# Small matrix products as four 64x64 tiles, in a graph network whose time is TensorE's

### Which function is being tuned?

```python
def reference(x, adj, W1, W2, b2, W3, b3):
    # mean: A x over the row sum of A, at least 1
    deg = jnp.clip(jnp.sum(adj, axis=2, keepdims=True), 1.0, None)
    x = _layernorm(x + jnp.matmul(adj / deg, x))
    # linear
    x = _layernorm(x + jnp.einsum('bnf,of->bno', jnp.einsum('bnm,bmf->bnf', adj, x), W1))
    # Chebyshev polynomial of L = I - D A D with d = rowsum ** -0.5, orders 0 to 3
    d = jnp.sum(adj, axis=-1) ** (-0.5)
    L = eye - d[:, :, None] * adj * d[:, None, :]
    polys = [eye, L]
    for _ in range(2, 4):
        polys.append(2.0 * jnp.matmul(L, polys[-1]) - polys[-2])
    prop = jnp.einsum('kbnm,bmc->kbnc', jnp.stack(polys), x)
    x = _layernorm(x + jnp.einsum('kbnc,kcd->bnd', prop, W2[:, 0]) + b2)
    # convolution
    hidden = jnp.einsum('blf,fo->blo', x, W3)
    x = _layernorm(x + jnp.einsum('bij,bjo->bio', adj, hidden) + b3)
    return x
```

### What was edited?

1. A fold no longer uses 128 rows of the array: each of its products has 64 rows by 64 columns of weights and 64 moving columns, and the four tiles of the array take turns (`fold_term`). LINEAR, CONV, MEAN from pair 3 on, CHEB0, CHEB1 and the transposition of x/d (`turn_x`) all go this way, with a piece of the identity as weights where only a transposition is wanted. The two graphs' results lie in two banks.
2. The transposed powers are kept (`x_t`, `power_t`), and one fold of CHEB2 adds four terms in PSUM, with residual and bias in the weights. `mix`, the stacking copies, the copy of the sum and VectorE's residual step of CHEB2 are gone; ScalarE squares and VectorE normalises CHEB2's result out of PSUM.
3. SECTIONS has another order, 21 sections for 20, with at most five such passes of 64x64 tiles in a row; where a section ends in CHEB2, its first three terms stand ahead of the wait for the last copy.
4. There are three tiles of y for two, outputs are stored from z, and the weights other than W1 are loaded later, by another queue.

```diff
+    ([(CHEB0, 0), (LINEAR, 3)], [(CHEB0, 0), ("x", 0), (LINEAR, 3)], [((CHEB0, 0), (LINEAR, 3)), (("x", 0),)]),
...
-    ([(CHEB1, 2), (CHEB2, 0), (CHEB1, 3)], [[(CHEB1, 2), (CHEB1, 3), (CHEB2, 0)]]),
-    ([(CHEB2, 1), (CHEB2, 2)], [[(CHEB2, 1), (CHEB2, 2)]]),
-    ([(CHEB2, 3), (CONV, 0)], [[(CONV, 0), (CHEB2, 3)]]),
+    ([(CHEB1, 2), (CHEB2, 0)], [(CHEB1, 2), (CHEB2, 0)], [((CHEB1, 2),), ((CHEB2, 0),)]),
+    ([(CHEB1, 3), (CHEB2, 1)], [(CHEB1, 3), (CHEB2, 1)], [((CHEB1, 3),), ((CHEB2, 1),)]),
+    ([(CONV, 0), (CHEB2, 2)], [(CONV, 0), (CHEB2, 2)], [((CONV, 0),), ((CHEB2, 2),)]),
+    ([(MEAN, 4), (CHEB2, 3)], [(MEAN, 4), (CHEB2, 3)], [((MEAN, 4),), ((CHEB2, 3),)]),
+    ([(MEAN, 5), (CONV, 1)], [(MEAN, 5)], [((MEAN, 5),)]),
+    ([(MEAN, 6), (CONV, 2)], [(MEAN, 6), (CONV, 1)], [((MEAN, 6), (CONV, 1))]),
...
+        def banks_of(use):
+            unit = unit_of(use)
+            both = two_banks[(len(SINGLES) // 2 + UNITS.index(unit)) % PAIRS_OF_BANKS]
+            own = slice(unit.index(use) * nodes // 2, (unit.index(use) + 1) * nodes // 2)
+            return both[:, :].rearrange("p (b c) -> p b c", b=2)[:, :, own]
...
             def turn_x(q):
...
                 for t in range(tiles):
-                    last = nc.tensor.transpose(bank_of(use)[:, t * P:(t + 1) * P],
-                                               x_over_d[q % SLOTS][:, 2 * t:2 * t + 2, :], ident[:, :])
+                    for g in range(2):
+                        for h in range(2):
+                            half = graph_rows(h)
+                            last = nc.tensor.matmul(banks_of(use)[graph_rows(g), h, t * feat:(t + 1) * feat],
+                                                    x_over_d[q % SLOTS][half, 2 * t + g, :], ident[half, half],
+                                                    start=True, stop=True)
...
+            def fold_term(use, rows_t, weight, row_tiles, first, final):
+                for t in row_tiles:
+                    for h in range(2):
+                        for g in range(2):
+                            n = t * P + h * feat
+                            last = nc.tensor.matmul(
+                                banks_of(use)[h * feat:(h + 1) * feat, g, t * feat:(t + 1) * feat],
+                                rows_t[graph_rows(g), n:n + feat], weight(graph_rows(g)),
+                                start=first and t == row_tiles[0], stop=final and t == row_tiles[-1],
+                                skip_group_check=True)
+                return last
...
+            def fold(s, q):
+                use = (s, q)
+                all_tiles = range(tiles)
                 if s == CHEB2:
+                    wait_banks(pe, use)
+                    pe.wait_ge(x_copied, X_USES.index(("x", q)) + 1)
+                    pe.wait_ge(powers_weighed, 5)
+                    for k, rows_t in enumerate((x_t[q % SLOTS], rows_t_of(CHEB0, q), rows_t_of(CHEB1, q))):
+                        fold_term(use, rows_t, lambda own: w_power[own, k, :], all_tiles, k == 0, False)
+                    pe.wait_ge(pt_copied, product_count(s, q))
+                    last = fold_term(use, rows_t_of(s, q), lambda own: w_power[own, 3, :], all_tiles, False, True)
...
-            def stack(use):
...
-            def copy_sum(q):
...
             def add_residual(s, q):
-                if s == CHEB2:
-                    nc.vector.tensor_tensor(graphs_of(y[q % 2]), own, by_graph(d, q), ALU.mult).then_inc(part_done, 1)
...
             def normalise(s, q):
+                if s == CHEB2:
+                    nc.vector.tensor_tensor(graphs_of(xf[k]), graphs_in((s, q)), by_graph(rstd, q), ALU.mult)\
+                        .then_inc(norm_done, 1)
+                    return
```

More of the change, by code:

```diff
@@ L13 @@
 A_BUFS = 3
-LAST_SLOTS = 3
 RING = 6
+PAIRS_OF_BANKS = RING // 2
 ROWS_T = 3
+Y_BUFS = 3
 MEAN, LINEAR, CHEB0, CHEB1, CHEB2, CONV = range(6)
-STAGES = (MEAN, LINEAR, CHEB0, CHEB1, CHEB2, CONV)
 NORMS = (MEAN, LINEAR, CHEB2, CONV)
@@ L34 @@
[L34 to L45, removed]
+    ([(LINEAR, 0), (MEAN, 3)], [(LINEAR, 0), (MEAN, 3)], [((LINEAR, 0), (MEAN, 3))]),
+    ([(LINEAR, 1), (LINEAR, 2)], [(LINEAR, 1), (LINEAR, 2)], [((LINEAR, 1), (LINEAR, 2))]),
+    ([(CHEB0, 0), (LINEAR, 3)], [(CHEB0, 0), ("x", 0), (LINEAR, 3)], [((CHEB0, 0), (LINEAR, 3)), (("x", 0),)]),
@@ new lines @@
+    ([(CHEB0, 1), (CHEB0, 2)], [(CHEB0, 1), ("x", 1), ("x", 2), (CHEB0, 2)],
+     [((CHEB0, 1), (CHEB0, 2)), (("x", 1), ("x", 2))]),
+    ([(CHEB0, 3), (CHEB1, 0), (CHEB1, 1)], [(CHEB0, 3), (CHEB1, 0), ("x", 3), (CHEB1, 1)],
+     [((CHEB0, 3), (CHEB1, 0)), (("x", 3),), ((CHEB1, 1),)]),
+    ([(CHEB1, 2), (CHEB2, 0)], [(CHEB1, 2), (CHEB2, 0)], [((CHEB1, 2),), ((CHEB2, 0),)]),
+    ([(CHEB1, 3), (CHEB2, 1)], [(CHEB1, 3), (CHEB2, 1)], [((CHEB1, 3),), ((CHEB2, 1),)]),
+    ([(CONV, 0), (CHEB2, 2)], [(CONV, 0), (CHEB2, 2)], [((CONV, 0),), ((CHEB2, 2),)]),
@@ new lines @@
+    ([(MEAN, 4), (CHEB2, 3)], [(MEAN, 4), (CHEB2, 3)], [((MEAN, 4),), ((CHEB2, 3),)]),
+    ([(MEAN, 5), (CONV, 1)], [(MEAN, 5)], [((MEAN, 5),)]),
+    ([(MEAN, 6), (CONV, 2)], [(MEAN, 6), (CONV, 1)], [((MEAN, 6), (CONV, 1))]),
+    ([(MEAN, 7), (CONV, 3)], [(MEAN, 7), (CONV, 2)], [((MEAN, 7), (CONV, 2))]),
+    ([(LINEAR, 4), (LINEAR, 5)], [(LINEAR, 4), (CONV, 3), (LINEAR, 5)], [((LINEAR, 4), (LINEAR, 5)), ((CONV, 3),)]),
+    ([(LINEAR, 6), (LINEAR, 7)], [(LINEAR, 6), (LINEAR, 7)], [((LINEAR, 6), (LINEAR, 7))]),
@@ new lines @@
+    ([(CHEB0, 4), (CHEB0, 5)], [(CHEB0, 4), ("x", 4), ("x", 5), (CHEB0, 5)],
+     [((CHEB0, 4), (CHEB0, 5)), (("x", 4), ("x", 5))]),
+    ([(CHEB0, 6), (CHEB0, 7), (CHEB1, 4)], [(CHEB0, 6), (CHEB0, 7), ("x", 6), ("x", 7), (CHEB1, 4)],
+     [((CHEB0, 6), (CHEB0, 7)), (("x", 6), ("x", 7)), ((CHEB1, 4),)]),
+    ([(CHEB1, 5), (CHEB2, 4)], [(CHEB1, 5), (CHEB2, 4)], [((CHEB1, 5),), ((CHEB2, 4),)]),
+    ([(CHEB1, 6), (CHEB2, 5)], [(CHEB1, 6), (CHEB2, 5)], [((CHEB1, 6),), ((CHEB2, 5),)]),
+    ([(CHEB1, 7), (CHEB2, 6)], [(CHEB1, 7), (CHEB2, 6)], [((CHEB1, 7),), ((CHEB2, 6),)]),
@@ L46 @@
+    ([(CONV, 4), (CHEB2, 7)], [(CONV, 4), (CHEB2, 7)], [((CONV, 4),), ((CHEB2, 7),)]),
+    ([(CONV, 5), (CONV, 6)], [(CONV, 5), (CONV, 6)], [((CONV, 5), (CONV, 6))]),
 ]
 LAST = (CONV, 7)
[L48 to L55, removed]
+PRODUCTS = FIRST + [step for products, _, _ in SECTIONS for step in products] + [LAST]
@@ L56, with folds_of @@
+def folds_of(uses):
+    return [use for use in uses if use[0] != "x"]
+FOLDED = FIRST + [step for _, uses, _ in SECTIONS for step in folds_of(uses)] + [LAST]
 NORM_STEPS = [step for step in FOLDED if step[0] in NORMS]
-PART_STEPS = [step for step in FOLDED if step[0] in (MEAN, CHEB2)]
-BIAS_STEPS = [step for step in FOLDED if step[0] in (LINEAR, CHEB2)]
+Y_STEPS = [step for step in NORM_STEPS if step[0] != CHEB2]
 POWER_STEPS = [step for step in FOLDED if step[0] in (CHEB0, CHEB1)]
 LINEAR_STEPS = [step for step in FOLDED if step[0] == LINEAR]
-COPIED_STEPS = [step for step in PRODUCTS if step[0] != CHEB2]
@@ L64 @@
[L64 to L68, removed]
+CHEB2_STEPS = [step for step in FOLDED if step[0] == CHEB2]
+X_USES = [use for _, uses, _ in SECTIONS for use in uses if use[0] == "x"]
+PASSING = [step for step in PRODUCTS if step[0] not in (CHEB0, CHEB1)]
@@ L74 @@
 IN_HALVES = 48
-JOBS_IN = [0, 1, 3, 5, 8, 7, 0, 2, 3, 3] + [0] * 10
+JOBS_IN = [0, 1, 3, 5, 8, 5, 2, 2, 2, 2, 2] + [0] * 10
 JOBS = [list(range(FIRST_LATER + sum(JOBS_IN[:k]), FIRST_LATER + sum(JOBS_IN[:k + 1]))) for k in range(len(SECTIONS))]
 CENTRE_IN = {4: 4, 5: 5, 6: 6, 7: 7}
[L80 to L96, removed]
+SINGLES = [("job", job) for job in range(8)]
+for q, use in enumerate(FIRST):
+    SINGLES += [("job", job) for job in range(8 * q + 8, 8 * q + 11)]
+    SINGLES += [("w1", 0)] if q == 1 else []
+    SINGLES += [use] + [("job", job) for job in range(8 * q + 11, min(8 * q + 16, EARLY))]
+HALVES = [("half", 0), ("half", 1)]
+USES = SINGLES + [use for _, uses, _ in SECTIONS for use in uses] + HALVES
+UNITS = [unit for _, _, units in SECTIONS for unit in units] + [(half,) for half in HALVES]
 def resnorm_kernel(nc, x, adj, w1, w2, b2, w3, b3, out):
@@ L142, in resnorm_kernel @@
         z = [sb(f"z{k}", [P, rows, feat]) for k in range(SLOTS)]
-        residual_of = {LINEAR: xf, CHEB2: xf, CONV: z}
-        y = [sb(f"y{k}", [P, rows, feat]) for k in range(2)]
-        square = [sb(f"square{k}", [P, rows, feat + 1]) for k in range(2)]
+        residual_of = {LINEAR: xf, CONV: z}
+        y = [sb(f"y{k}", [P, rows, feat]) for k in range(Y_BUFS)]
+        square = [sb(f"square{k}", [P, rows, feat + 1]) for k in range(Y_BUFS)]
         pt_sb = [sb(f"pt_sb{k}", [P, nodes]) for k in range(ROWS_T)]
-        first_two = [[sb(f"first_two{k}_{g}", [P, nodes]) for g in range(2)] for k in range(SLOTS)]
-        last_two = [[sb(f"last_two{k}_{g}", [P, nodes]) for g in range(2)] for k in range(LAST_SLOTS)]
+        x_t = [sb(f"x_t{k}", [P, nodes]) for k in range(SLOTS)]
```

(264 more changed lines are left out.)

341 lines of the change are left out of this document (147 added, 194 removed).

### What does the profiler show before the change?

One profiled execution on the slowest core, in us unless ns is written; L12 is line 12 of the kernel. 1 busy time (PEld: TensorE's weight loads), 2 busy tenths in 40 slices (PEclk: granted clock), 3 DMA queues, 4 the chain that ended last, 5 costly groups with the idle time before them and its releaser, 6 DMA issues.

```text
span 245.5 us, 3636 instructions
## 1 busy us (share of the span) xinstructions
PE 236.3 (96%) x1331; PEld 109.3 (45%) x1331; DVE 146.0 (59%) x263; ACT 101.4 (41%) x176; POOL 108.4 (44%) x98
## 2 busy tenths in 40 slices
PE   7999999999999999999999999999999999999990
PEld 7674554355343534334344344444534334334370
DVE  0475985887690845886797886667411105175564
ACT  2553525231691923733322221322593735542241
POOL 1425184599740000418528438699600002245653
PEclk9999999999999999999999999999999999999999
DMA  7999999600047588570011011000000000000004
GB/s 258 394 330 326 245 211 215 121 0 0 3 104 144 140 193 192 110 152 0 0 47 43 0 43 40 6 0 0 3 0 1 3 0 0 0 3 0 21 24 130
DMA packets 38882, 21.48 MB, mean 88 GB/s; under 512 B 18512, under 2 KB 37008, under 8 KB 38864
## 3 DMA queue, kind: packets, MB, share of 16 engines
q1 hardware_dynamic: 37776, 20.59, 33.4%
q0 software_dynamic: 256, 0.26, 0.7%
q10 hardware_dynamic: 832, 0.39, 0.6%
HBM read 19.14 MB, written 2.10 MB: 86 GB/s over the span
## 4 chain that ended last, share of the span: by engine, by line
PE 90%; DMA 6%; ACT 1%; SPq 1%; POOL 1%; DVE 0%; POOLq 0%; issue 0%
PE pt L543 66%; DMA a_rows<-in_adj_dram 6%; PE ring L550 5%; PE ring L564 3%; PE ring L606 3%; PE ring L602 3%; PE ring L498 3%; PE ring L559 3%; PE ring L574 2%; PE pt L640 1%; PE ring L510 1%; POOL rstd L1089 1%; ACT pt_sb L710 0%; POOLq L124 0%; SPq L441 0%; SPq L429 0%
## 5 line engine op out<-in xcount | busy, mean ns | idle before, releaser
L1035 POOL TENSOR_TENSOR rstd<-var_eps,minus_half 128x8 f32<-128x8 f32 x31 | 50.5, 1642 | 116.2 <-DVE var_eps L873 116.2
L543 PE MATMUL pt<-at,z 128*64 128x512 f32 x384 | 84.9, 595 | 0.0
L543 PE MATMUL pt<-at,xf 128*64 128x512 f32 x240 | 53.9, 595 | 0.0
L543 PEld LDWEIGHTS pt<-at,z 128*64 128x64 f32 x384 | 26.9, 137 | 49.8 <-issue 49.7
L688 ACT ACTIVATE pt_sb<-pt 128x512 f32<-128x512 f32 x39 | 23.2, 596 | 61.8 <-PE pt L543 61.4
L881 DVE TENSOR_TENSOR xf<-y,rstd 128x512 f32<-128x512 f32 x31 | 26.0, 838 | 26.9 <-POOL rstd L1035 26.9
L714 ACT ACTIVATE square<-y 128x512 f32<-128x512 f32 x31 | 19.5, 633 | 45.1 <-DVE y L868 33.9
L891 DVE TENSOR_TENSOR z<-ring,inv_sum 128x512 f32<-128x512 f32 x16 | 10.4, 683 | 34.4 <-PE ring L550 34.4
L543 PEld LDWEIGHTS pt<-at,xf 128*64 128x64 f32 x240 | 16.8, 137 | 30.5 <-issue 30.3
L543 PE MATMUL pt<-at,centred 128*64 128x512 f32 x128 | 29.0, 595 | 0.0
L825 DVE STREAM_TRANSPOSE at<-a_rows 128x512 f32<-128x512 f32 x36 | 23.0, 686 | 2.8 <-DMA a_rows<-in_adj_dram 2.8
(11 more groups left out here) (83 smaller groups left out, 222.2 us busy)
## 6 DMA issues: line engine op xcount, KB each, us to landing
a_rows<-in_adj_dram SPq DMA_DIRECT2D x5, 1024.0 KB, 9.2
a_rows<-in_adj_dram SPq DMA_DIRECT2D x20, 256.0 KB, 6.5
a_rows<-in_adj_dram SPq DMA_DIRECT2D x32, 128.0 KB, 3.4
a_rows<-in_adj_dram SPq DMA_DIRECT2D x4, 512.0 KB, 4.7
centred<-in_x_dram SPq DMA_DIRECT2D x11, 128.0 KB, 4.4
out_dram<-xf SPq DMA_DIRECT2D x7, 128.0 KB, 1.9
centred<-in_x_dram SPq DMA_DIRECT2D x20, 32.0 KB, 3.3
out_dram<-xf SPq DMA_DIRECT2D x20, 32.0 KB, 1.7
```

Source lines behind the costliest of these rows:

```text
L543: last = nc.tensor.matmul(pt[n % 2][g * feat:(g + 1) * feat, :], source[:, g * tiles + c, :], at[q % AT_SLOTS][:, g, c, :], start=(c == 0) ...
L1035: nc.gpsimd.tensor_tensor(cols_of(rstd, q), cols_of(var_eps, q), minus_half[:, :], ALU.pow)\
```

### How fast was the old version?

| what | before |
|---|---|
| time, median of 3 runs | 246.98 us |
| the profiled execution | 247.28 us, span 245.5 us |
| TensorE matmuls busy | 236.3 us, 96% of the span, 1331 instructions |
| VectorE, ScalarE, GpSimd busy | 146.0, 101.4, 108.4 us |
| TensorE's share of the chain that ended last | 90% |
| TensorE's granted clock, 40 slices | 9 tenths or more in every slice |

### What did the forecast say?

The prediction took TensorE, its matmuls busy for 96% of the span, to bound the kernel wherever the change acts. It summed 246.98 - 10 (folds) - 1.5 (ended waits) + 2.5 (new waits) = 238 us, range 231 to 262 us.

### What happened to the run time?

Slower: a run takes 1.4% more time than it did.

The kernel after takes 250.37 us, the median of four runs (249.91 to 251.53), beside 246.88 us for the kernel before: a ratio of 1.0144, 95% interval 1.0104 to 1.0185. It is slower by 1.4%: clear of the noise, though less than 2%. The experiments were timed beside the kernel before at 247.22 us, and their ratios are to that.

The account below looks back on a forecast made before the run.

Parts of the forecast that it names:

- 10 us less for the folds: Folds on TensorE's chain: 76 passes take 34 us in all, where 44.4 us were at stake.
- 1.5 us less for waits that end: TensorE's waits for ScalarE's copy of the sum (0.61 us, the like assumed in later pairs) go: some 1.5 us.
- 2.5 us more for new waits: On TensorE: 0.45 us folds no longer cover the preceding product's 0.6 us copy, plus changes between tile shapes: 2.5 us.
- folds in four tiles take half of a narrow fold's time: TensorE passes: with four tiles at once, each streams half its columns and takes 0.45 us instead of 0.9 us.
- The old folds were put at 44.4 us: Replaced folds on TensorE's chain: about 45.7 us, less three early transpositions of 0.44 us that stay.
- The rival that was named: TensorE passes: issuing holds pairs at 28 ns, not 14; a pass takes 0.9 us, kernel about 270 us; slower: 0.28.
- the end would stay as it is: Start and end of the kernel: both stay nearly as they are, with no term in the sum.

### Why was the prediction wrong?

The forecast was 238 us: 10 us less for the folds, 1.5 us less for waits that end, 2.5 us more for new waits. The result was 250.37 us beside 246.88 us, slower by 1.4%.

**The main cause is a wait that the forecast did not have: TensorE stands still for two blocks of the adjacency matrices that VectorE turns too late, and then runs at half its clock.** The change moves the last two blocks of pair 7 one section later in VectorE's program:

```diff
-JOBS_IN = [0, 1, 3, 5, 8, 7, 0, 2, 3, 3] + [0] * 10
+JOBS_IN = [0, 1, 3, 5, 8, 5, 2, 2, 2, 2, 2] + [0] * 10
```

The entries are blocks per section. The product of MEAN 7 opens the twelfth section in both kernels; the last two blocks now belong to the eleventh, the one behind the variances and the other behind the normalisations of the folds that end that same section. The product can be finished only when fold, residual, squares, variances, both roots on GpSimd (3.25 us), the normalisations and the last block (0.7 us) are through, a chain of 8.8 us from 134.0 to 142.8 us in which TensorE has less than one product to do. The section took 17.16 us where 8.11 us are needed: 5.0 us idle, 4.0 us at the lower clock. With nothing changed but these blocks, one section earlier, the kernel took 242.79 us, 0.983 of the kernel before. With nothing changed in the kernel before but its last two blocks moved into the eleventh section, that took 255.59 us, 1.034 of it. Both ways the two blocks are worth 3% of the time (7.6 and 8.4 us), more than the 4.4 us that the change wins without them.

**That folds in four tiles take half of a narrow fold's time was right, but not for every pass.** The forecast put a pass (16 products on 64x64 tiles) at 0.45 us and 76 of them at 34 us. They take 0.47 us, and 0.62 to 0.69 us when a pass follows products. With the blocks put right, the two lines of these passes are 13.9% and 1.6% of a span of 240.5 us, 37.3 us, for 72 of the passes; the other four ran beside waits for ScalarE's copies. The old folds were put at 44.4 us; the gain is 7 us and not 10. At 0.47 us the 72 passes would be 33.8 us, and the 3.5 us above that are the dearer first passes. The kernel before shows such a surcharge too, in its chain:

```profile
167.38 0.87 PE ring L559 x16
168.25 6.87 PE pt L543 x32
175.12 0.59 PE ring L574 x4
175.70 0.44 PE ring L550 x4
176.14 0.44 PE ring L574 x4
```

A transposition in one tile of 128x128 takes 0.59 us behind a product, whose tiles are 128x64, and 0.44 us behind another transposition; a narrow fold in tiles of 128x64 (L559) pays nothing of the kind behind a product: it takes 0.87 us there, and two in a row take 1.79 us. So the change brought the surcharge to folds that had been free of it, and the forecast had only a part of its 2.5 us for that. The Trainium skill, "TensorEngine Tiling (Array Packing)", under "Key Properties", says that a change of tiling mode drains TensorE; the 0.15 to 0.22 us more on a first pass fit that, but no run here changes the tile shape alone.

**The rival that was named, pairs of load and matmul held at 28 ns by issuing, did not come about.** 32 pairs in 0.47 us are 14.7 ns each, where the closest pairs quoted from the kernel before were 56 ns apart.

**The step that failed is the term of 2.5 us for all new waits, put down to ScalarE's copies and changes of tile shape.** The copies were sized well: three such waits of 0.6 us are in the chain ahead of the last section, and one in it. The wait for the two blocks, at 9.05 us with the clock, was not in the term at all. What failed was that the forecast looked for new waits only where the folds had changed. The work that the same list of sections hands to VectorE, with a deadline at a TensorE product, was not followed. The profile before held the warning:

```profile
142.24 1.30 DVE L825 STREAM_TRANSPOSE at<-a_rows 128x512 f32<-128x512 f32 x2
...
142.76 3.65 PE L543 MATMUL pt<-at,centred 128*64 128x512 f32 x16
```

There the last two blocks were turned by 143.5 us, and the product of MEAN 7, begun at 142.76 us, needed them for its second half, from about 144.6 us. They came with 1 us to spare, and a section later had to be too late.

**That the end would stay as it is was off by 1 us.** From the last full product to the end it takes 13.5 us after, for 12.6 us before. VectorE now waits until both folds of the last section are done, since they share two banks. With banks of their own for these two folds, in addition to the earlier blocks, the stretch was 12.6 us again and the kernel took 241.53 us.

With the blocks put right, the kernel is still some 5 us above the forecast. In the traces about 3 us of this are the dearer first passes, 0.9 us the end, and 1.1 us one product whose delay stays open.

What stays open: in the kernel after, a product at 228.1 us takes 1.1 us more than its like, with a gap of 0.42 us for which the trace names no wait. The kernel with the earlier blocks has the same gap at the same instruction; with the last two folds in banks of their own as well, that product took 0.5 us more than its like, and one before it 0.4 us more. The program has twice the instructions (7673 for 3636) and the queue that loads them moved 0.44 MB for 0.18 MB; whether that is the cause was not tried.

### What carries over to other kernels?

When a change moves sections about, list for every engine what it must have done by which product, not only the work that the change is about: a small item (0.7 us of VectorE) behind a long chain (8.8 us) can cost more than all folds give back. In an in-order program, place work that another engine waits for ahead of the chain that hangs on the same section's results. And judge a change with such a slip put right before dropping it: here 1.4% slower became 1.7% faster, and 2.3% with the tail mended.

### What did the runs show of the hardware?

The clock made a wait of 5.0 us cost 9.05 us. TensorE ran half a product and then stood idle for 3.6 us, from 135.8 to 139.4 us; the granted clock was 0.65 from 137 to 140 us and 0.50 from 140 to 148 us: 1.2 GHz instead of 2.4. Matmul records of the products, 592 ns elsewhere, took up to 1116 ns. With TensorE at work again from 142.8 us on, the clock was back at 0.97 in the stretch from 148 to 151 us. It fell to 0.50 as well after idle stretches of 2.3 and 0.8 us with 1.1 us of work between them, in the kernel with CONV 3's product ahead of MEAN 7's. The Trainium skill, "TensorE: Matmul & The Clock Gate", under "What's actually happening", gives a core by itself just these two levels, and the rows agree: 0.65 and 0.97 are means of stretches that hold both.

Pairs of weight load and matmul on 64x64 tiles of float32 followed each other at 14.7 ns, with a record of 218 ns each. The Trainium skill, on the same page under "Wait — 56ns, not 53.3ns?", puts the start-to-start of matmuls at no less than about 25 ns; by it a pass would be 0.8 us, an estimate from that figure and 32 pairs. Here, with four tiles in turn, the measurement is lower and decides. The Trainium skill, on the same page under "Measured speedup vs the span model", counts about 4 ns of issue overhead for each further tile of a pack, and 14.7 ns a pair does not contradict that.
